# A cross network on one core: VectorE works in half batches, and SyncE issues stores and loads in one queue

## The edit

VectorE now does two chunks of batch n, the scan of batch n-1 and the finish of its first tile, then the other two chunks of batch n and the finish of the second tile of batch n-1. SyncE issues everything: the store of tile n, then the load into the slot of tile n-2 (`LAG = 2`), that is, the load of tile n+6, which waits for the store of tile n-2. ScalarE issues no DMA any more. The loops over rounds are unrolled. The computation is the same.

```diff
@@ -33,6 +19,7 @@
 HALF_BANKS = 4
 S = 16
 PIECES = 4
+LAG = 2
 
 
 def cross_network(nc, x, w, b, out):
@@ -139,10 +126,24 @@
                     sp.wait_ge(scratch_filled, n_halves)
                     sp.wait_ge(weights_ready, 1)
                 sp.dma_start(tiles[:, s, :], x[s * P:(s + 1) * P, :]).then_inc(x_landed[s], 16)
-            with sp.Fori(1, n_rounds) as r:
-                for s in range(n_slots):
-                    sp.wait_ge(y_stored[s], r * 16)
-                    sp.dma_start(tiles[:, s, :], x[bass.ds((r * n_slots + s) * P, P), :]).then_inc(x_landed[s], 16)
+            for n in range(n_tiles - TB):
+                sp.wait_ge(tiles_done, n + 1)
+                sp.dma_start(out[n * P:(n + 1) * P, :], tiles[:, n % n_slots, :]).then_inc(y_stored[n % n_slots], 16)
+                into = n - LAG + n_slots
+                if n_slots <= into < n_tiles:
+                    s = into % n_slots
+                    sp.wait_ge(y_stored[s], into // n_slots * 16)
+                    sp.dma_start(tiles[:, s, :], x[into * P:(into + 1) * P, :]).then_inc(x_landed[s], 16)
+
+            for n in range(TB * PIECES):
+                s = n_slots - TB + n // PIECES
+                at = slice(n % PIECES * PW, (n % PIECES + 1) * PW)
+                sp.wait_ge(tiles_done, n_tiles - TB + n + 1)
+                sp.dma_start(out[(n_tiles - n_slots + s) * P:(n_tiles - n_slots + s + 1) * P, at],
+                             tiles[:, s, at]).then_inc(y_stored[s], 16)
+            for s in range(n_slots):
+                last_stores = 1 if s < n_slots - TB else PIECES
+                sp.wait_ge(y_stored[s], 16 * (n_rounds - 1 + last_stores))
 
         @block.gpsimd
         def _(pool):
@@ -188,47 +189,26 @@
             act.wait_ge(cw_all_ready, 1)
             nc.scalar.copy(cw[:], cw_all[:]).then_inc(cw_ready, 1)
 
-            def make_growth(batch, first=False):
+            def spread_dots(batch):
                 act.wait_ge(blocks_used, (batch + 1) * NCHUNK)
-                if first:
+                if batch == 0:
                     act.wait_ge(group_mask_ready, 1)
-
                 for g in range(G):
                     nc.scalar.activation(spread[:, :, :, g, :], dots[:], ACT.Copy,
                                          scale=group_mask[:, g:g + 1]).then_inc(dots_spread, 1)
+
+            def make_growth(batch):
                 act.wait_ge(turned_ready, batch + 1)
-                if not first:
+                if batch > 0:
                     act.wait_ge(scale_ready, batch * TB)
                 nc.scalar.activation(growth[:], turned[:], ACT.Identity,
                                      bias=ones[:, 0:1]).then_inc(growth_ready, 1)
 
-            def store(batch, round_, q):
-                for t in range(TB):
-                    s = q * TB + t
-                    act.wait_ge(tiles_done, batch * TB + t + 1)
-                    act.dma_start(out[bass.ds((round_ * n_slots + s) * P, P), :],
-                                  tiles[:, s, :]).then_inc(y_stored[s], 16)
-
-            make_growth(0, first=True)
-            for q in range(1, BR):
-                store(q - 1, 0, q - 1)
-                make_growth(q)
-            with act.Fori(1, n_rounds) as r:
-                store(r * BR - 1, r - 1, BR - 1)
-                make_growth(r * BR)
-                for q in range(1, BR):
-                    store(r * BR + q - 1, r, q - 1)
-                    make_growth(r * BR + q)
-
-            for n in range(TB * PIECES):
-                s = n_slots - TB + n // PIECES
-                at = slice(n % PIECES * PW, (n % PIECES + 1) * PW)
-                act.wait_ge(tiles_done, n_tiles - TB + n + 1)
-                act.dma_start(out[(n_tiles - n_slots + s) * P:(n_tiles - n_slots + s + 1) * P, at],
-                              tiles[:, s, at]).then_inc(y_stored[s], 16)
-            for s in range(n_slots):
-                last_stores = 1 if s < n_slots - TB else PIECES
-                act.wait_ge(y_stored[s], 16 * (n_rounds - 1 + last_stores))
+            spread_dots(0)
+            make_growth(0)
+            for batch in range(1, n_batches):
+                spread_dots(batch)
+                make_growth(batch)
 
         @block.vector
         def _(dve):
@@ -263,48 +243,39 @@
             for t in range(1, TB):
                 transpose_tile(t)
 
-            def transpose_chunk(batch, q, c):
-                nc.vector.transpose(blocks[:, c, :, :].rearrange("p t n -> p (t n)"),
-                                    tiles[:, q * TB:(q + 1) * TB, c * CH:(c + 1) * CH]
-                                    ).then_inc(blocks_ready, 1)
-
-            def scan(batch, q):
+            def transpose_chunks(batch, chunks):
+                at = batch * TB % n_slots
+                for c in chunks:
+                    dve.wait_ge(blocks_used, (batch - 1) * NCHUNK + c + 1)
+                    nc.vector.transpose(blocks[:, c, :, :].rearrange("p t n -> p (t n)"),
+                                        tiles[:, at:at + TB, c * CH:(c + 1) * CH]
+                                        ).then_inc(blocks_ready, 1)
+
+            def scan(batch):
                 dve.wait_ge(growth_ready, batch + 1)
                 for t in range(TB):
-                    nc.vector.tensor_tensor_scan(scale[:, q % 2, t, 0:L], growth[:, t, 0:L], cw[:, 0:L],
+                    nc.vector.tensor_tensor_scan(scale[:, batch % 2, t, 0:L], growth[:, t, 0:L], cw[:, 0:L],
                                                  1.0, ALU.mult, ALU.add).then_inc(scale_ready, 1)
 
-            def finish(batch, q, t):
-                s = q * TB + t
+            def finish(batch, t):
+                s = (batch * TB + t) % n_slots
                 dve.wait_ge(scale_ready, batch * TB + t + 1)
                 nc.vector.scalar_tensor_tensor(out=tiles[:, s, :], in0=tiles[:, s, :],
-                                               scalar=scale[:, q % 2, t, L - 1:L], in1=c_last[:],
+                                               scalar=scale[:, batch % 2, t, L - 1:L], in1=c_last[:],
                                                op0=ALU.mult, op1=ALU.add).then_inc(tiles_done, 1)
 
-            def transpose_and_finish(batch, q, landed, last=False):
-
-                for s in range(q * TB, (q + 1) * TB):
-                    dve.wait_ge(x_landed[s], landed)
-                for c in range(NCHUNK):
-                    dve.wait_ge(blocks_used, (batch - 1) * NCHUNK + c + 1)
-                    transpose_chunk(batch, q, c)
-                finish(batch - 1, (q - 1) % BR, TB - 1)
-                scan(batch, q)
-                for t in range(0 if last else TB - 1):
-                    finish(batch, q, t)
-
-            dve.wait_ge(scratch_copied, n_halves)
-            dve.wait_ge(cw_ready, 1)
-            scan(0, 0)
-            for t in range(TB - 1):
-                finish(0, 0, t)
-            for q in range(1, BR):
-                transpose_and_finish(q, q, 16)
-            with dve.Fori(1, n_rounds - 1) as r:
-                for q in range(BR):
-                    transpose_and_finish(r * BR + q, q, r * 16 + 16)
-            for q in range(BR):
-                transpose_and_finish((n_rounds - 1) * BR + q, q, n_rounds * 16, last=(q == BR - 1))
+            for batch in range(1, n_batches):
+                for n in range(batch * TB, (batch + 1) * TB):
+                    dve.wait_ge(x_landed[n % n_slots], (n // n_slots + 1) * 16)
+                transpose_chunks(batch, range(0, NCHUNK // 2))
+                if batch == 1:
+                    dve.wait_ge(scratch_copied, n_halves)
+                    dve.wait_ge(cw_ready, 1)
+                scan(batch - 1)
+                finish(batch - 1, 0)
+                transpose_chunks(batch, range(NCHUNK // 2, NCHUNK))
+                finish(batch - 1, 1)
+            scan(n_batches - 1)
 
             dve.wait_ge(scale_ready, n_tiles)
             for n in range(TB * PIECES):
@@ -312,7 +283,7 @@
                 s = n_slots - TB + t
                 at = slice(n % PIECES * PW, (n % PIECES + 1) * PW)
                 nc.vector.scalar_tensor_tensor(out=tiles[:, s, at], in0=tiles[:, s, at],
-                                               scalar=scale[:, (BR - 1) % 2, t, L - 1:L], in1=c_last[:, at],
+                                               scalar=scale[:, (n_batches - 1) % 2, t, L - 1:L], in1=c_last[:, at],
                                                op0=ALU.mult, op1=ALU.add).then_inc(tiles_done, 1)
 
         @block.tensor
```

## What the kernel has to compute

```python
x0 = inputs
def step(x, wb):
    wi, bi = wb
    xw = jnp.matmul(x, wi)          # one number per row
    x_new = x0 * xw + bi + x
    return (x_new, None)
x, _ = jax.lax.scan(step, inputs, (w, b))
```

## The kernel as it stood

| | before |
|---|---|
| time, median of 3 runs | 1411.83 us (1409.92 to 1413.0) |
| profiled execution, its span | 1412.7 us |
| VectorE (DVE) busy | 1151.1 us (81%) |
| TensorE (PE) busy | 694.4 us (49%) |
| ScalarE (ACT) busy | 95.6 us (7%) |
| queue of the loads, share of 16 DMA engines | 49.8%, 269.13 MB |
| queue of the stores, share of 16 DMA engines | 47.1%, 268.44 MB |
| DMA, mean over the span | 381 GB/s |

### Its profile

The page is one execution under the profiler, slowest core; times in us unless marked ns, Lnnn a source line. Parts: engine busy times, 40 slices in busy tenths (PEclk is TensorE's granted clock), DMA queues, the critical chain, the costliest instruction groups (busy, mean ns, idle before and its releaser), DMA issues.

```text
span 1412.7 us, 20472 instructions
## 1 busy us (share of the span) xinstructions
PE 694.4 (49%) x8724; PEld 662.6 (47%) x8724; DVE 1151.1 (81%) x529; ACT 95.6 (7%) x324; POOL 7.2 (1%) x32
## 2 busy tenths in 40 slices
PE   7455455364454553553544544535436445455352
PEld 4445455354454453553544544535435445455352
DVE  4879788878788797787887877878878878779777
ACT  1000000000000000000000000000000000000000
POOL 2000000000000000000000000000000000000000
PEclk9777676777676776766766767667677777677776
DMA  9999999999999999999999999999999999999956
GB/s 318 372 407 387 386 397 394 395 401 388 392 389 383 381 401 394 383 386 391 389 381 394 386 387 383 392 385 387 393 387 391 387 388 386 390 379 393 392 244 263
DMA packets 38016, 537.63 MB, mean 381 GB/s; under 512 B 4254, under 2 KB 4446, under 8 KB 5470
## 3 DMA queue, kind: packets, MB, share of 16 engines
q1 hardware_dynamic: 18716, 269.13, 49.8%
q10 hardware_dynamic: 19296, 268.44, 47.1%
HBM read 269.12 MB, written 268.44 MB: 381 GB/s over the span
## 4 chain that ended last, share of the span: by engine, by line
DVE 61%; issue 20%; PE 7%; ACT 6%; ACTq 2%; DVEq 1%; DMA 1%; SPq 0%
DVE blocks L267 40%; DVE tiles L280 20%; PE turned L364 7%; ACT spread L197 5%; ACTq L209 2%; ACT growth L202 1%; DMA tiles<-in_L_rec_w_dram 1%; DVE scale L274 1%; PE dots L350 1%; DVEq L289 1%; DVE tiles L314 1%; ACTq L201 0%; ACTq L192 0%; DVEq L279 0%; DVEq L272 0%
## 5 line engine op out<-in xcount | busy, mean ns | idle before, releaser
L350 PE MATMUL dots<-blocks,weights 128*64 128x128 f32 x8192 | 585.8, 316 | 466.8 <-DVE blocks L267 466.1
L350 PEld LDWEIGHTS dots<-blocks,weights 128*64 128x64 f32 x8192 | 570.2, 165 | 473.0 <-DVE blocks L267 472.0
L280 DVE SCALAR_TENSOR_TENSOR tiles<-tiles,scale,c_last 128x4096 f32<-128x4096 f32 x126 | 562.5, 4464 | 0.0
L267 DVE STREAM_TRANSPOSE blocks<-tiles 128x2048 f32<-128x2048 f32 x252 | 559.7, 2279 | 0.0
L274 DVE TENSOR_TENSOR_SCAN scale<-growth,cw 128x6 f32<-128x6 f32 x128 | 15.7, 164 | 244.5 <-ACT growth L202 244.5
L364 PE MATMUL turned<-layer_sel,spread 128*128 128x8 f32 x512 | 92.5, 308 | 227.9 <-ACT spread L197 227.9
L364 PEld LDWEIGHTS turned<-layer_sel,spread 128*128 128x128 f32 x512 | 86.6, 255 | 243.3 <-ACT spread L197 243.3
L197 ACT ACTIVATE spread<-dots,group_mask 128x128 f32<-128x128 f32 x256 | 73.0, 368 | 1179.0 <-DVE tiles L280 1168.4
L202 ACT ACTIVATE growth<-turned,ones 128x16 f32<-128x16 f32 x64 | 17.5, 273 | 103.8 <-PE turned L364 103.8
L242 DVE STREAM_TRANSPOSE blocks<-tiles 128x1024 f32<-128x1024 f32 x8 | 9.2, 1210 | 8.8 <-DMA tiles<-in_r_inputs_dram 8.8
L332 PE MATMUL scratch<-tiles,ones 6*128 6x512 f32 x16 | 14.4, 1076 | 2.0 <-ACT c_last L187 2.0
(11 more groups left out here) (18 smaller groups left out, 5.3 us busy)
## 6 DMA issues: line engine op xcount, KB each, us to landing
tiles<-in_r_inputs_dram SPq DMA_DIRECT2D x128, 2048.0 KB, 11.3
out_dram<-tiles ACTq DMA_DIRECT2D x126, 2048.0 KB, 9.6
out_dram<-tiles ACTq DMA_DIRECT2D x8, 512.0 KB, 3.1
tiles<-in_L_rec_w_dram SPq DMA_DIRECT2D x4, 96.0 KB
strips_b<-in_L_rec_b_dram SPq DMA_DIRECT2D x1, 96.0 KB, 2.0
strips_w<-in_L_rec_w_dram SPq DMA_DIRECT2D x1, 96.0 KB, 2.0
tiles<-in_L_rec_b_dram SPq DMA_DIRECT2D x1, 96.0 KB
```

The lines of the kernel that those rows point to most:

```text
L267: nc.vector.transpose(blocks[:, c, :, :].rearrange("p t n -> p (t n)"), tiles[:, q * TB:(q + 1) * TB, c * CH:(c + 1) * CH]).then_inc(block ...
L280: nc.vector.scalar_tensor_tensor(out=tiles[:, s, :], in0=tiles[:, s, :], scalar=scale[:, q % 2, t, L - 1:L], in1=c_last[:], op0=ALU.mult, ...
L350: last = nc.tensor.matmul(dots[at:at + KM * Q, :, :, :], weights[:, c * KB + k:c * KB + k + KM, :], blocks[:, c, :, k * Q:(k + KM) * Q], s ...
```

## Timing with the edit

Run time went down by 6.6%.

| | before | after |
|---|---|---|
| time | 1411.81 us median of 4 (1409.92 to 1413.0) | 1322.2 us median of 4 (1313.09 to 1334.92) |
| profiled execution, its span | 1412.7 us | 1311.2 us |
| VectorE busy | 1151.1 us | 1150.8 us |
| DMA, mean over the span | 381 GB/s | 410 GB/s |

The ratio is 0.9344, with a 95% interval of 0.9309 to 0.938: 6.6% faster.

A forecast was written before the change was run, and what follows sets the result against it. The prediction took the DMA engines as the bound: 537.6 MB at 412 GB/s is 1,305 us, plus about 8 us at the start and 8 us at the end, 1,321 us. It predicted 1,320 us, range 1,284 to 1,375 us.

The forecast's parts named there:

- The new order on VectorE hides the 3.8 us: On VectorE, 9.0 us of work between a batch's last transpose and its scans removes their 3.8 us wait per batch.
- batch of 22.2 us: VectorE before the change: 18.4 us of work for two tiles plus the scans' 3.8 us wait.
- VectorE won't set the end, the DMA engines will: VectorE would need some 1,190 us; the DMA engines, already at a share of 0.99, need longer.
- A share of 0.99 at 388 GB/s needn't be the ceiling: Transfers before came at VectorE's pace; loads alone ran at 428 GB/s, so the rate could pass 392 GB/s.
- The one queue never runs dry: In SyncE's queue up to four 2 MB transfers stand, and a load waits for a store issued two tiles earlier.
- 412 GB/s: Expected DMA rate in the new order, making 1,305 us for the 537.6 MB.
- 16 us for the start and the end: About 8 us of slow transfers during inputs and setup, and about 8 us finishing the last batch.
- two bounds: DMA rates: 392 GB/s at a share of 1.0 (1,372 us) and 428 GB/s for loads alone (1,256 us).
- Its way to the other side: Stores and loads alternating in one queue run at only 370 GB/s, about 1,470 us; chance of slower 0.05.
- the later wait for a store: On SyncE, the load waits for a store issued two tiles earlier, expected to help keep the queue filled.

## Review

### Why the prediction was right, and where it missed

**The main cause.** Before, VectorE had 18.4 us of work in a batch and then waited 3.8 us for the growth factors, 244.5 us in all. The larger part of each wait came from ScalarE, 2.4 us on average: in one batch the dots were ready at 614.40 us, but it spread them at 617.31 us, because its program had it issue the store of a tile first, and so wait until VectorE had finished that tile. The change takes the wait away twice: it takes the stores off ScalarE, and it puts 9 us of other work on VectorE between a batch's last transpose and its scans (the half-batch order). The wait is 1.5 us in total after. Then the transfers set the time, at 410 GB/s over the span in place of 381, and 140.9 us come back as waits before the transposes, for tiles that have not landed. Either cure is enough. With only that one store moved behind the growth factors the kernel took 1288.06 us; with only the half-batch order, ScalarE still standing at the store, 1286.9 us; with the change's DMA issue alone, stores and loads in one queue of SyncE and VectorE in its old order, 1309.63 us. The whole change took 1319.16 us, so each of these alone gained more than all of it together.

**"The new order on VectorE hides the 3.8 us": right, but the origin of the wait was missed.** The half-batch order does it alone, as said. But the forecast named the growth factors of ScalarE as what the scans wait for and did not ask what held ScalarE up. About 152 of the 244.5 us were a wait in its program order, to be seen in the row of the spread, whose releaser was a VectorE finish and not the dots. That row points to the fix of moving one store. The forecast's batch of 22.2 us was also a little long: 64 of them are 1,421 us, more than the span of 1412.7 us, and the trace has 21.6 us a batch.

**"VectorE won't set the end, the DMA engines will": right.** With the transposes cut to a quarter of their columns VectorE was busy for 748.1 us in place of 1150.8 us, and the kernel took 1332.18 us, no less than the 1319.16 us of the full change. In the profile of the full change the chain that ended last is DMA for 63% of the span.

**"A share of 0.99 at 388 GB/s needn't be the ceiling": right.** At a share of 1.01 the kernel after moves 430 GB/s in its first part, nearly as the loads alone did at the start of the kernel before (428 GB/s from 22 to 30 us). By the Trainium skill, "DMA: Bandwidth & Descriptors", section "Where 436 GB/s comes from", the 16 ports between the DMA engines and SBUF cap the traffic at 435 GB/s; the trace agrees, since no stretch of 200 us or more is above 431 GB/s. The same section of the Trainium skill says that between HBM and SBUF a limit of about 358 GB/s for each core binds first; the 430 GB/s measured here, with one core running, are above it, and the measurement decides.

**"The one queue never runs dry", at 412 GB/s, with 16 us for the start and the end: the queue held, but that the sum met the time is luck.** The DMA share stays at 1.00 or more from 100 us to 1270 us, so the queue doesn't run dry. But in the profiled execution the rate from 100 to 1200 us is (430 x 300 + 426 x 300 + 406 x 300 + 404 x 200) / 1100 = 418 GB/s, above the 412. At 418 GB/s 537.6 MB take 1,286 us and not 1,305 us, so the start and the end cost 25 us of its 1311.2 us, and not the 16 us forecast. The two errors have opposite signs and leave a sum 10 us too long for this execution; the median run was 6 to 9 us slower than the profiled one, which makes up most of the rest. The 412 was a mean of two bounds and not a mechanism; it fell between two regimes of this kernel, about 430 and about 405 GB/s, of which the forecast knew nothing. Its way to the other side, a rate of 370 GB/s for stores and loads that alternate in one queue (no row gave that figure), did not come: the lowest long stretch has 404 GB/s.

**The way of issuing was taken for a help, and it costs.** The forecast counted the single queue and the later wait for a store in its favour. Against a kernel with the same VectorE order, two queues, and each load issued as soon as the store out of its slot has landed (1287.78 us), the change is 31 us slower. With the stores back in the second queue, but each load held until the tile two later is finished as well, it is 1310.54 us, though one of its four executions took 1293.92 us. So about 23 of the 31 us go with this rule for the loads; the other 9 may be the single queue, within the spread of the runs. With the single queue and this rule but VectorE in its old order the kernel took 1309.63 us, so part of the 31 us may also lie in how the half-batch order and the single queue go together.

**What stays open.** Why the rate falls to about 405 GB/s in the second half, at an unchanged DMA share, wasn't settled. It falls in all four kernels that hold each load until a later tile is finished (to 397 to 414 GB/s from 700 us on), and in the three faster kernels without this rule it stays at 421 GB/s or more. But the rule needn't delay loads at that time: with the stores in the second queue it held back only about the first six of 120 loads, and after that SyncE waited for stores to land, as it does without the rule. What shows the fall is how long single packets take, below.

### What to carry to other kernels

When an in-order engine both computes and issues stores, look at what released its first computing instruction of each round: if it is the engine that finishes the tile to be stored, and not the one that makes its own input, issue that store after the computation. Here moving one store brought 123 us of 1411, more than a reordering over three engines. And take no DMA share near 1 for a ceiling while some engine's chain also fills the period; compare GB/s at the same share in another stretch, and try each load as soon as its slot is free: here the kernels that did so took 1287 to 1288 us, and those that waited for one more tile 1310 us or more by the median.

### What the runs showed of the hardware

The same DMA share covered rates from 387 to 431 GB/s. The trace's records of the 16 KB packets (one row of a tile) show where it goes: most take 611 ns, and 16 engines x 16,384 B / 611 ns is 429 GB/s. In the slower stretches a part of them takes much longer: in the kernel before, one in a hundred takes 1,208 ns or more.

```
16 KB packets, mean ns (share of them over 700 ns); times from the span's start
kernel                                 100-400 us    400-700 us    700-1000 us
before                                 659 (12.2%)   668 (13.5%)   667 (13.9%)
after                                  612 (0.3%)    618 (1.9%)    646 (8.1%)
before, DMA issue of the change        614 (0.7%)    613 (0.3%)    642 (7.8%)
after, stores in a second queue        613 (0.2%)    624 (3.8%)    640 (7.2%)
half batches, two queues, no load rule 614 (0.6%)    620 (2.5%)    623 (3.5%)
before, one store moved                613 (0.2%)    616 (1.2%)    622 (2.6%)
```

All kernels but the first start at 612 to 614 ns and drift up; how far differs with how the transfers are issued. The kernel before, whose transfers came at VectorE's pace, was in the slow regime from the start: 16 x 16,384 B / 668 ns is 392 GB/s, and at a share of 0.99 that is its 388 GB/s. In the kernel with half batches and two queues the long packets of the stretch from 700 to 1000 us are all loads (7.1% of them, and 0.0% of the stores). Why a packet takes longer stays open.

The Trainium skill, "HBM Reference", section "Specifications (TRN2)", puts a core that streams alone at about 425 GB/s; this case, with one core running, agrees: 418 GB/s over the span with the store moved, and 430 GB/s in the best 300 us.

The Trainium skill, "DMA: Bandwidth & Descriptors", section "Issuing engines are not separate DMA queues", says that transfers issued by several engines run on the same 16 DMA engines, and that spreading them only saves issue time. The shares agree (the two queues of the kernel with one store moved took 50.0% and 49.5% of the same engines); the rule for when a load is issued went with 23 us, and for the number of queues itself the runs leave about 9 us open.
